# Reordering the fill of an attention pipeline and the routing gap before an expert FFN

**Profile.** One profiled execution on the slowest core, in us unless ns is written; L12 is line 12 of the kernel. 1 busy time (PEld: TensorE's weight loads), 2 busy tenths in 40 slices (PEclk: granted clock), 3 DMA queues, 4 the chain that ended last, 5 costly groups with the idle time before them and its releaser, 6 DMA issues.

```text
span 307.7 us, 7978 instructions
## 1 busy us (share of the span) xinstructions
PE 280.5 (91%) x2810; PEld 243.7 (79%) x2810; DVE 229.2 (74%) x534; ACT 187.6 (61%) x447; POOL 130.9 (43%) x152
## 2 busy tenths in 40 slices
PE   6986988999999999998848899999999999999990
PEld 3665767888888988885425789999999999999980
DVE  4578576899999999876883877777776776777730
ACT  2267388889999999899201635645545556456420
POOL 3041153667767768789051023423324324233121
PEclk9998799999999999999778999999999999999997
DMA  6956134444553275810011011111111211111000
GB/s 171 322 195 221 44 113 154 156 153 156 170 170 141 66 240 175 283 34 17 3 38 47 2 36 36 38 54 28 55 46 36 60 39 46 34 39 53 15 2 0
DMA packets 20052, 28.38 MB, mean 92 GB/s; under 512 B 2717, under 2 KB 16671, under 8 KB 20016
## 3 DMA queue, kind: packets, MB, share of 16 engines
q1 hardware_dynamic: 16960, 21.97, 21.6%
q0 software_dynamic: 2240, 5.12, 5.8%
q10 hardware_dynamic: 816, 0.79, 0.8%
HBM read 23.67 MB, written 5.11 MB: 94 GB/s over the span
## 4 chain that ended last, share of the span: by engine, by line
PE 67%; DVE 17%; ACT 8%; issue 4%; DMA 1%; POOL 0%; SPq 0%; DVEq 0%; ACTq 0%
PE ps L1283 6%; PE ps L1310 6%; PE ps L1312 6%; PE ps L1284 6%; PE ps L1311 6%; PE ps L1286 6%; PE ps L1167 4%; PE ps L1139 4%; PE ps L1104 3%; PE ps L1059 3%; PE ps L1149 3%; PE ps L1133 2%; DVE row_max L805 2%; PE ps L1262 2%; DVE weights_even L797 1%
## 5 line engine op out<-in xcount | busy, mean ns | idle before, releaser
L543 POOL DMA_INDIRECT out<-weights_even,idx_out x23 | 23.3, 1015 | 92.7 <-DVE weights_even L1026 92.7
L687 ACT ACTIVATE w_qo<-ps,stage 128x128 f32<-128x128 f32 x184 | 52.3, 372 | 16.2 <-PE ps L1286 16.2
L1283 PE MATMUL ps<-xt_pair,weights_even 128*128 128x128 f16 x184 | 40.3, 219 | 1.3 <-DVE xt_pair L1002 1.2
L1284 PE MATMUL ps<-xt_pair,weights_even 128*128 128x128 f16 x184 | 40.3, 219 | 0.0
L1283 PE MATMUL ps<-xt_pair,weights_odd 128*128 128x128 f16 x184 | 40.3, 219 | 0.0
L1284 PE MATMUL ps<-xt_pair,weights_odd 128*128 128x128 f16 x184 | 40.3, 219 | 0.0
L1286 PE MATMUL ps<-xt_pair,weights_even 128*128 128x128 f16 x184 | 40.3, 219 | 0.0
L1286 PE MATMUL ps<-xt_pair,weights_odd 128*128 128x128 f16 x184 | 40.3, 219 | 0.0
L983 DVE CAST work_a<-w_qo 128x512 f16<-128x512 f32 x46 | 19.7, 427 | 24.4 <-DVE stats L991 14.8
L985 DVE TENSOR_TENSOR work_c<-w_qo,work_a 128x512 f16<-128x512 f32 x46 | 32.3, 703 | 1.6
L506 POOL TENSOR_TENSOR weights_even<-weights_odd,weights_even 128x256 f16<-128x256 f32 x32 | 22.5, 735 | 22.7 <-ACT weights_even L609 22.7
(11 more groups left out here) (188 smaller groups left out, 795.4 us busy)
## 6 DMA issues: line engine op xcount, KB each, us to landing
weights_odd<-w SPq DMA_DIRECT2D x16, 512.0 KB, 4.3
weights_even<-w SPq DMA_DIRECT2D x16, 512.0 KB, 3.9
x_rows<-x_now SPq DMA_DIRECT2D x16, 128.0 KB, 1.7
stage<-x SPq DMA_DIRECT2D x3, 512.0 KB, 9.1
stage<-x SPq DMA_DIRECT2D x2, 256.0 KB, 6.8
stage<-x_rows,idx_in POOLq DMA_INDIRECT x23, 3.0
out<-weights_even,idx_out POOLq DMA_INDIRECT x23, 2.5
work_a<-ctx ACTq DMA_DIRECT2D x1, 256.0 KB, 3.0
```

The source lines that it names most:

```text
L543: pool.indirect_dma_start(out, bass.IndirectOffsetOnAxis(ap=idx_out[:, a:a + 1], axis=0), y_rows[:, :], None, bounds_check=last_row, oob_i ...
L687: ins = nc.scalar.activation(h_full[:, cols], ps_h[1 - odd][:, cols], ACT.Relu, bias=b1_slots[:, f, bass.ds(a + 1, 1)])
L1283: pe.matmul(o, w_hi, x_hi[:, c, :], start=(c == 0), stop=False)
L1284: pe.matmul(o, w_hi, x_lo[:, c, :], start=False, stop=False)
```

**Timings so far.**

- median of 3 runs: 309.12 us (307.27 to 309.19)
- profiled execution, its own time: 309.7 us
- span of that execution in the trace: 307.7 us
- mean granted TensorE clock: 0.967
- PE busy: 280.5 us (91%)
- DVE busy: 229.2 us (74%)
- ACT busy: 187.6 us (61%)
- POOL busy: 130.9 us (43%)

**Task.**

```python
def _L0_xattn_ref(Q, K, V, mask, WQ, bQ, WK, bK, WV, bV, WO, bO):
    q, k, v = Q @ WQ + bQ, K @ WK + bK, V @ WV + bV      # 16 heads of 16; 64 keys
    scores = jnp.einsum('bhqd,bhkd->bhqk', q, k) / np.sqrt(16)
    scores = jnp.where(mask == 0, -jnp.inf, scores)
    out = jnp.einsum('bhqk,bhkd->bhqd', softmax(scores), v)
    return out @ WO + bO
def _L0_ffn_ref(x, w_gate, b_gate, W1, b1, W2, b2):       # 2048 rows, 8 experts
    probs = softmax(x_flat @ w_gate + b_gate)
    route_p, route_idx = max(probs), argmax(probs)
    h = relu(einsum('nd,edm->enm', x_flat, W1) + b1)      # 256 -> 1024
    y = einsum('enm,emd->end', h, W2) + b2                # 1024 -> 256
    return y[route_idx, arange(n)] * route_p
x = x + tanh(g_xattn) * _L0_xattn_ref(layernorm(x), ctx, ctx, mask, ...)  # x: (4, 512, 256), ctx: (4, 64, 256)
x = x + tanh(g_ffn) * _L0_ffn_ref(layernorm(x), ...)
```

**Patch.** Fill: the loads of wk and wq go from ScalarE's queue to SyncE's, behind the first rows of x; the second tile is normalised and transposed ahead of the first step; the values are made later in a step; the remaining statistics of x are taken in 4, then 3, 3 and 4 tiles (before: 2, then 4 and 8); the ones columns of the values are written by GpSimd; the bias of the output is made in the middle of step 0. Weights: each split on ScalarE and VectorE stands one step sooner, and loads run one chunk further ahead. Gap: the picks are computed from float16 pairs, the gate values of the slots are computed inside slot step 0 (their matmuls in step 1), the last split of W2 leaves the gap, and there are fewer constant matmuls. Slots: outputs alternate between two PSUM banks and two row buffers.

```diff
...
@@ -44,9 +44,11 @@
 SLOTS = TILES + E - 1
 NONE = N
 EPS = 1e-5
-SPLIT_AT = (3, 10)
+SPLIT_AT = (2, 9)
 POOL_CUTS = 4
 AHEAD = 4
+FIRST = 6
+WARM_TAIL = (5, 4, 8)
 PSC = 4096.0
 WSC = 16.0
 CHUNKS = 2 * E
...
             sp.dma_start(mcol_i[:, :], mask_col).then_inc(mcol_loaded, 16)
             sp.dma_start(c32_sb[:, :], c32).then_inc(c32_loaded, 16)
             sp.dma_start(x_sb[:, 0:2, :], x[0:2 * P, :].rearrange("(t p) d -> p t d", p=P)).then_inc(x_first, 16)
+            sp.dma_start(wk_sb, wk.rearrange("(c p) d -> p c d", p=P)).then_inc(wk_loaded, 16)
+            sp.dma_start(wq_sb[:, :, :], wq.rearrange("(c p) d -> p c d", p=P)).then_inc(wq_loaded, 16)
             sp.dma_start(bcol_sb[:, :], bias_cols).then_inc(bcol_loaded, 16)
             sp.dma_start(wv_sb, wv.rearrange("(c p) d -> p c d", p=P)).then_inc(wv_loaded, 16)
...
@@ -431,23 +440,24 @@
             sp.wait_ge(x_loaded[B - 1], 16)
             sp.wait_ge(wo_loaded, 16)
             load_weights(0, 0)
-            last_weights_loaded(1)
-            load_weights(1, 1)
-
-            for t in range(TILES - 2):
+            for t in range(1, 3):
+                last_weights_loaded(t)
+                load_weights(t, t % 2)
+
...
                     sp.wait_ge(b12_step, 6)
                     load_biases(1)
-                last_weights_loaded(t + 2)
-                load_weights(t + 2, t % 2)
+                last_weights_loaded(t + 3)
+                load_weights(t + 3, (t + 3) % 2)
                 store_rows(t)
...
@@ -481,6 +491,15 @@
 
             pool.memset(v_blk[:, :, :, :], 0.0).then_inc(v_zeroed, 1)
             pool.memset(b12_f[:, :], 0.0).then_inc(b12_zeroed, 1)
+            pool.wait_ge(v_zeroed, 1)
+            pool.wait_ge(b12_zeroed, 1)
+            pool.wait_ge(mcol_ready, 1)
+            for n in range(2):
+                half = slice(n * KEYS, (n + 1) * KEYS)
+                pool.tensor_copy(
+                    v_blk[half, :, :, 2 * DK + n],
+                    mcol[half, :].unsqueeze(2).to_broadcast([KEYS, B, PAIRS])).then_inc(ones_spread, 1)
+                pool.wait_ge(ones_spread, n + 1)
 
             pool.wait_ge(k_copied, DC)
...
@@ -565,16 +583,20 @@
             act.wait_ge(ctx_turned, 1)
             nc.scalar.activation(ctx_t.rearrange("p c b k -> p (c b k)"), ps_x, ACT.Copy
                                  ).then_inc(ctx_copied, 1)
+            def deviations(n, tiles):
+
+                act.wait_ge(var_ready, n)
+                nc.scalar.activation(rstd[:, tiles], rstd[:, tiles], ACT.Sqrt).then_inc(std_ready, 1)
+
+            deviations(1, slice(0, 2))
             act.wait_ge(mix_made, 1)
             nc.scalar.activation(ctx_x.rearrange("p c r -> p (c r)"), ps_q, ACT.Copy).then_inc(mix_copied, 1)
-
-            def deviations(n, tiles):
-
-                act.wait_ge(var_ready, n)
-                nc.scalar.activation(rstd[:, tiles], rstd[:, tiles], ACT.Sqrt).then_inc(std_ready, 1)
-
-            deviations(1, slice(0, 2))
             act.wait_ge(bq4_ready, 1)
+
+            def copy_first(t):
+                act.wait_ge(turned_x, t + 1)
+                nc.scalar.activation(xt_pair[:, 0, :, :].rearrange("p c t -> p (c t)"), ps_x[:, 0:D], ACT.Copy
+                                     ).then_inc(copied_x, 1)
 
             def keys_to_sbuf():
...
-                if tile(i + 2) or tile(i - 2):
+                if i == -2:
+                    copy_first(0)
+                if 2 <= i + 2 < TILES or tile(i - 2):
                     act.wait_ge(turned_x, i + 3)
                     lo, hi = (0 if tile(i + 2) else 1), (2 if tile(i - 2) else 1)
                     nc.scalar.activation(
                         xt_pair[:, lo:hi, :, :].rearrange("p i c t -> p (i c t)"),
                         ps_x[:, lo * D:hi * D], ACT.Copy).then_inc(copied_x, 1)
-                if i == -1:
-                    values(0)
-                    keys_to_sbuf()
+                if i == TILES:
+                    load_sqrt()
                 if tile(i):
                     for h in range(2):
...
                                              ACT.Identity, bias=bq4[:, c:c + 1],
                                              scale=DK ** -0.5).then_inc(q_copied, 1)
-                if 0 <= i < B - 1:
...
                     nc.scalar.activation(probs[:, :], shifted[:, :], ACT.Exp).then_inc(exp_made, 1)
-                if i == 0:
-                    deviations(3, slice(TPB, TILES))
+                if i == -1:
+                    values(0)
+                    keys_to_sbuf()
+                if 0 <= i < B - 1:
+                    values(i + 1)
+                if i == 1:
+                    deviations(3, slice(FIRST, TILES))
                     load_exp()
-                if tile(i - 1):
-                    split_high(i - 1, 1 - odd)
+                if tile(i):
+                    split_high(i, odd)
 
             def before(i):
                 if i == -1:
-                    deviations(2, slice(2, TPB))
+                    deviations(2, slice(2, FIRST))
                     act.wait_ge(gates_loaded, 16)
                     nc.scalar.activation(tanh_g[:, :], gates_sb[:, :], ACT.Tanh).then_inc(tanh_ready, 1)
-                if i == TILES:
...
@@ -746,9 +777,12 @@
                 share[:, :].unsqueeze(2).to_broadcast([P, B, KEYS]), ALU.is_equal, ALU.mult))
             nc.vector.tensor_tensor(mixer[:, :, :], mixer[:, :, :], diagonal, ALU.add).then_inc(mixer_ready, 1)
 
-            def statistics(tiles, loaded):
-                dve.wait_ge(loaded, 16)
+            def statistics(tiles, loaded=None):
                 for t in tiles:
+                    if loaded:
+                        dve.wait_ge(loaded, 16)
+                    else:
+                        dve.wait_ge(x_loaded[t // TPB], 16)
                     ins = nc.vector.bn_stats(x_stats[:, t, :], x_sb[:, t, :])
...
 
             normalise(0)
-
-
-
+            dve.wait_ge(turned_x, 1)
+            normalise(1)
             dve.wait_ge(k_made, 1)
             for c in range(DC):
...
@@ -789,8 +822,8 @@
                     ALU.add, ALU.mult)
             ins.then_inc(keys_ready, 1)
 
-            link(prep, statistics(range(2, TPB), x_loaded[0]))
-            variances(slice(2, TPB))
+            link(prep, statistics(range(2, FIRST)))
+            variances(slice(2, FIRST))
 
             def split_w2_low(t, odd):
                 dve.wait_ge(w2_hi_made, t + 1)
...
                                             row_max[:, :].unsqueeze(2).to_broadcast([P, HEADS, KEYS]),
                                             ALU.subtract).then_inc(shift_made, 1)
-                if tile(i - 2) and not (isinstance(i, int) and i == TILES + 1):
-                    split_w2_low(i - 2, odd)
+                if tile(i - 1):
+                    split_w2_low(i - 1, 1 - odd)
                 if tile(i - 1):
                     dve.wait_ge(out_made, i)
...
-                    if i + 3 > 0:
-                        dve.wait_ge(turned_x, i + 3)
+                    inverse_deviations(2, slice(2, FIRST))
+                if i == 3:
+                    inverse_deviations(3, slice(FIRST, TILES))
+                if 2 <= i + 3 < TILES:
+                    dve.wait_ge(turned_x, i + 3)
                     normalise(i + 3)
+                if i == 0:
+                    dve.wait_ge(bo_loaded, 16)
+                    dve.wait_ge(bo_made, 1)
+                    dve.wait_ge(tanh_ready, 1)
+                    link(prep, nc.vector.tensor_tensor(bo_g[:, :], ps_out[:, 0:D], bo_sb, ALU.add))
+                    nc.vector.tensor_scalar(bo_g[:, :], bo_g[:, :], tanh_g[:, 0:1], None, ALU.mult
+                                            ).then_inc(bo_ready, 1)
...
                     nc.vector.tensor_copy(var2[:, bass.ds(i - 1, 1)], mv[:, 1:2]).then_inc(var_kept, 1)
                 if i == -1:
-                    statistics(range(TPB, 2 * TPB), x_loaded[1])
+                    statistics(range(FIRST, FIRST + 3))
                 if i == 0:
-                    for n in range(2, B):
-                        last = statistics(range(n * TPB, (n + 1) * TPB), x_loaded[n])
-                    link(prep, last)
-                    variances(slice(TPB, TILES))
+                    statistics(range(FIRST + 3, FIRST + 6))
+                if i == 1:
+                    link(prep, statistics(range(FIRST + 6, TILES)))
+                    variances(slice(FIRST, TILES))
                 if tile(i):
 
...
@@ -859,20 +898,6 @@
 
             def before(i):
 
-                if i == 0:
-                    dve.wait_ge(v_zeroed, 1)
-                    for n in range(2):
-                        half = slice(n * KEYS, (n + 1) * KEYS)
-                        nc.vector.tensor_copy(
-                            v_blk[half, :, :, 2 * DK + n],
-                            mcol[half, :].unsqueeze(2).to_broadcast([KEYS, B, PAIRS])).then_inc(ones_spread, 1)
-                if i == 1:
```

(195 more changed lines are left out.)

95 lines of the change are left out of this document (42 added, 53 removed).

**After the run.** Change in run time: -1.6%.

The changed kernel took 303.87 us (300.83 to 304.49) against 308.57 us of the kernel before on the same chip: ratio 0.984, 95% interval 0.980 to 0.987. The forecast was 296.8 us, between 292.5 and 302.5. The profiled execution took 303.5 us, span 301.5 us.

| event | before | after | gained since the row above |
|---|---|---|---|
| row maximum of tile 2 | 32.14 | 25.34 | 6.80 |
| row maximum of tile 3 | 40.63 | 38.70 | -4.87 |
| row maximum of tile 4 | 50.12 | 51.59 | -3.40 |
| row maximum of tile 5 | 57.95 | 60.13 | -0.71 |
| row maximum of tile 15 | 127.52 | 129.69 | 0.01 |

What follows compares the result with a forecast made beforehand. In each place a chain of waits, not the busiest engine, was taken to set the time. Fill 5 + tail 1.3 + gap 5.2 + slots 0.8 = 12.3 us off 309.1 gave 296.8 us, between 292.5 and 302.5.

Steps and rivals of the forecast that it cites:

- The fill: Start of the kernel: spreading the statistics removes TensorE's 2.96 us wait for VectorE; 5 us gained, earlier splits taking some back.
- way to the slower side: VectorE's stall in slot step 0 costs some 4 us, half clock in fill and gap 12 more: about 313 us; chance 0.02.
- The tail of the tiles: End of the tile pipeline: the 1.28 us table load ahead of the last attention copy leaves the chain; 1.3 us gained.
- The gap: Between tiles and slots: fewer constant matmuls 3.2 us, picks 1.5, last W2 split 1.13; 5.8 us, counted as 5.2.
- The 0.6 us that were held back: In the gap: 5.8 us counted as 5.2, as gathered rows may arrive last and TensorE start slots at lower clock.
- The slots: First slots: TensorE is busy 5.60 of 7 us, partly for want of gate values; two output banks gain 0.8 us.
- one term of four: The fill's 5 us gain, among the summed terms fill 5, tail 1.3, gap 5.2 and slots 0.8 us.

**Why the prediction was wrong.**

The main cause of the measured outcome: the gap and the slots alone gave what the whole change gave, and the new fill, forecast to gain 5 us, lost 2.2 us, which about cancels what the shorter tail and the split that left the gap save. With the gap's and the slots' parts alone the kernel took 303.0 us against 307.9, ratio 0.985; the full change has 303.9 us, ratio 0.984. The new fill did start the attention sooner, the row maximum of tile 2 (VectorE's first operation on its scores) at 25.34 us instead of 32.14, but tile 5 came at 60.13 us instead of 57.95. The 6.8 us gained were lost within two steps of the tile pipeline, and 2.2 more by the third.

- **The fill was forecast at 5 us gained, with the splits that start a step sooner taking only some of it back. This step failed.** The prediction counted the wait on VectorE that the change removes, rightly, and did not price what stands next in ScalarE's program. ScalarE's split of a weight chunk, 3.1 us, now runs in step 0 ahead of the attention copy of step 1 (the copy that TensorE's output matmuls wait for), and the late square root with its two table loads, 3.0 us, moved from step 0 into step 1, where the second split follows it. TensorE waited 1.94, 2.94 and 1.62 us for these copies in steps 1, 2 and 3; before the change it waited nothing, 1.36 and 0.91 us. In the kernel before, the table loads ran at 27.7 to 30.8 us, beside the wait on VectorE, where TensorE did not need ScalarE.
- **The clock about doubled the loss, and the sum had no term for it in the fill.** The prediction named a half clock there only as a way to the slower side, for want of constant matmuls. After the waits of 1.94 and 2.94 us the granted clock was 0.50 (1.2 GHz) in 32 to 36 us, 0.51 in 36 to 40 us, and 0.65 in 44 to 48 us. With constant matmuls of TensorE in all three waits the clock stayed at 1.00 (2.4 GHz), tiles 2 to 5 took 30.1 us instead of 34.8, and the kernel took 299.9 us, ratio 0.974. Thus 4.7 of the 9.0 us by which this stretch had become longer came back with the clock, and 4.3 stayed. The stretch of 25.8 us before the change has a low clock of its own, to 35 us, which this division leaves in. The Trainium skill, "TensorE: Matmul & The Clock Gate", Part 1, says that a clock gate passes half of the pulses or all of them by how busy the engine has recently been. The trace agrees in that its lowest and highest rows are 0.50 and 1.00.
- **The place of the table loads is one part of the fault.** Moved a step later, into a stretch where ScalarE waits for TensorE anyway, and nothing else changed, they leave a kernel of 298.4 us, ratio 0.965, inside the forecast range of 292.5 to 302.5. Tile 5 then came 5.4 us sooner than in the changed kernel. At least 2.4 us of it, between tiles 3 and 4, follow the moved loads; 2.9 were already there at tile 3, before they run, where the clock was low for about 3 us and not 10 after nearly the same wait. The Trainium skill, "ScalarE: Activation LUTs", section "What ACT_TABLE_LOAD costs", gives about 1283 ns for the load and about 1380 ns more for a drain, 2.66 us for a switch. The trace has 1.28 us for the load and the next activation right behind it (load at 37.45, activation at 38.74 us), so here the load alone counts.
- **The splits that start a step sooner are the other part, but are not simply to be put back.** With them in their old step, tile 5 came 5.3 us sooner than in the changed kernel. But the last split of W2 (1.13 us) then stood in the gap again, and ScalarE's last split ahead of its copy for the last gate logits (1.39 us); the gap took 19.9 us instead of 16.6. The kernel took 304.7 us, no gain on the changed kernel. No run here moves both the table loads and the splits, so the two gains are not shown to add up.
- **The tail of the tiles was forecast at 1.3 us and gave 1.24 us**, from the row maximum of tile 15 to the gap's first operation.
- **The gap was forecast at 5.2 us and gave 6.5 us.** The twelve fewer constant matmuls gave 3.3 us (3.2 forecast), the four large picks 1.07 us and the two smaller ones 0.37 (1.5 forecast for both), the split that left 1.13. The 0.6 us that were held back for late rows and a low clock were not needed: the clock was 1.00 from 160 to 170 us (0.78 in that stretch before the change), and the rank matmuls, which no term had counted, took 0.55 us instead of 0.94. One large pick went from 0.68 to 0.42 us. The Trainium skill, "VectorE: DVE Perf Modes", section "The perf-mode tier table", has 16-bit operands at twice the rate of 32-bit ones for a tensor_tensor. The trace agrees but for what each operation costs beside its elements.
- **The slots were forecast at 0.8 us and gave 0.6 us.** VectorE waited 0.79 us in slot step 0 for TensorE's gate matmuls, not the 4 us of the way to the slower side.

So the direction, the tail and the slots held, the gap was forecast somewhat low, and one term of four had the wrong sign. It was the term with the least measured ground: rows were read for the wait that goes, and none for what the engines do in the next two steps.

**What to carry to other kernels.**

When a wait goes, read the next engine's program in its order and ask what now stands between its last result and the operation that the next step needs; work that was free beside the old wait, as a table load, must be given a new place to hide. Put such work behind the copies that another engine waits for, where its own engine waits next. A wait of TensorE can cost more than its length: here the low clock behind waits of 1.94 and 2.94 us cost 4.7 us. So remove such waits together or bridge all of them: bridging the first alone gave no gain that stands clear of the noise here.

**What the runs showed of the hardware.**

The clock fell behind a wait of 1.94 us between busy stretches. With the table loads a step later and constant matmuls in step 1 it fell behind waits of 0.79, 0.77 and 0.84 us within 9 us. With the table loads a step later alone, waits of 1.63, 0.84 and 1.62 us within 13 us left it at 1.00. How long it stayed low did not follow the wait: about 3 us after 1.93 us of idle (table loads later), 10 after 1.94 (the changed kernel), 13 after 3.68 (constant matmuls in step 1 alone), and 3 after 4.06 (the splits in their old step), with TensorE busy once it had work again. The executions of the changed kernel spread over 300.8 to 304.5 us, with a mean clock of 0.985 in the fastest and 0.965 in the slowest. What decides whether the clock falls and for how long is open; no run here isolates it.
